# A linear cross attention rewritten as a pipeline over sequences, inside a four-layer decoder kernel

**Profiler page.** One profiled execution on the slowest core, in us unless ns is written; L12 is line 12 of the kernel. 1 busy time (PEld: TensorE's weight loads), 2 busy tenths in 40 slices (PEclk: granted clock), 3 DMA queues, 4 the chain that ended last, 5 costly groups with the idle time before them and its releaser, 6 DMA issues.

```text
span 2143.1 us, 31823 instructions
## 1 busy us (share of the span) xinstructions
PE 1858.4 (87%) x11438; PEld 1371.8 (64%) x11438; DVE 1491.2 (70%) x2537; ACT 1075.8 (50%) x2335; POOL 1080.2 (50%) x789
## 2 busy tenths in 40 slices
PE   7577789799899996899999999778888789787999
PEld 6111148545789874677777777667777655445887
DVE  5688853465754575777777776689999968575443
ACT  4444431344222265666666666467666656534443
POOL 2599940121790074755555554699999800012321
PEclk9689899589899999999999999999999899898999
DMA  4211001030400000100000001000000020000000
GB/s 160 47 35 35 0 1 60 18 158 0 178 1 1 1 23 29 50 24 1 1 1 1 1 1 40 20 1 1 1 1 28 1 81 1 1 0 1 6 9 8
DMA packets 22173, 54.96 MB, mean 26 GB/s; under 512 B 8463, under 2 KB 13752, under 8 KB 19592
## 3 DMA queue, kind: packets, MB, share of 16 engines
q1 hardware_dynamic: 22024, 53.01, 7.4%
HBM read 44.61 MB, written 1.05 MB: 21 GB/s over the span
## 4 chain that ended last, share of the span: by engine, by line
PE 55%; DVE 17%; POOL 12%; issue 8%; ACT 6%; SPq 1%; DMA 0%; DVEq 0%; POOLq 0%; ACTq 0%
POOL sbuf L1306 5%; PE psum L4138 4%; DVE sbuf L2282 3%; PE psum L4201 3%; PE psum L3492 2%; POOL sbuf L1314 2%; DVE psum L3104 1%; PE psum L4613 1%; POOL sbuf L1107 1%; PE psum L4634 1%; PE psum L4620 1%; PE psum L4298 1%; PE psum L4170 1%; PE psum L4186 1%; PE psum L4142 1%
## 5 line engine op out<-in xcount | busy, mean ns | idle before, releaser
L1306 POOL TENSOR_TENSOR sbuf<-sbuf 128x1035 f32<-128x1035 f32 x128 | 248.5, 1971 | 0.9 <-ACT sbuf L1940 0.9
L4298 PE MATMUL psum<-sbuf 128*128 128x128 f32 (+1 forms) x1024 | 146.0, 293 | 58.8 <-ACT sbuf L1967 43.3
L1967 ACT ACTIVATE sbuf<-sbuf 128x1001 f32<-128x1001 f32 (+1 forms) x128 | 141.9, 1139 | 96.1 <-DVE sbuf L3112 62.8
L4298 PEld LDWEIGHTS psum<-sbuf 128*128 128x128 f32 (+1 forms) x1024 | 126.9, 153 | 79.9 <-ACT sbuf L1967 60.2
L1261 POOL TENSOR_TENSOR sbuf<-sbuf 128x512 f32<-128x512 f32 x64 | 66.7, 1042 | 184.7 <-DVE sbuf L2976 184.7
L1107 POOL TENSOR_TENSOR sbuf<-sbuf 128x1024 f32<-128x1024 f32 x64 | 149.8, 2354 | 16.9 <-DVE sbuf L2282 16.9
L2282 DVE TENSOR_TENSOR_SCAN sbuf<-psum,sbuf 128x1024 f32<-128x1024 f32 x64 | 144.9, 2279 | 12.6 <-ACT psum L1427 7.4
L3440 PE MATMUL psum<-sbuf 96*128 96x512 bf16 x256 | 84.1, 441 | 74.8 <-DVE sbuf L2282 32.4
L1881 ACT ACTIVATE sbuf<-psum,sbuf 128x128 f32<-128x128 f32 x256 | 90.5, 365 | 107.3 <-DVE sbuf L2970 107.3
L1427 ACT ACTIVATE psum<-psum,sbuf 128x1016 f32<-128x1016 f32 x64 | 69.0, 1081 | 126.2 <-PE psum L3440 126.2
L3104 DVE SCALAR_TENSOR_TENSOR psum<-sbuf,psum 128x1024 f32<-128x1024 f32 (+1 forms) x96 | 122.3, 1274 | 9.8 <-PE psum L4288 2.2
(11 more groups left out here) (880 smaller groups left out, 5118.0 us busy)
## 6 DMA issues: line engine op xcount, KB each, us to landing
sbuf<-sbuf SPq DMA_DIRECT2D x42, 128.0 KB, 2.4
sbuf<-w_p_d SPq DMA_DIRECT2D x8, 512.0 KB, 3.8
sbuf<-w_qkv_d SPq DMA_DIRECT2D x3, 768.0 KB, 4.3
sbuf<-w_e_d SPq DMA_DIRECT2D x1, 2048.0 KB, 7.8
sbuf<-w_gu_d SPq DMA_DIRECT2D x1, 2048.0 KB, 9.5
sbuf<-w_gu_d SPq DMA_DIRECT2D x2, 1024.0 KB, 8.0
sbuf<-w_dn_d SPq DMA_DIRECT2D x1, 2048.0 KB, 15.9
sbuf<-w_q_d SPq DMA_DIRECT2D x1, 2048.0 KB, 8.0
```

Source lines behind the costliest of these rows:

```text
L1306: pool.tensor_tensor(P_r[g % 7][:, :, :], rows.unsqueeze(2).to_broadcast([128, 23, 45]), cols.unsqueeze(1).to_broadcast([128, 23, 45]), AL ...
L1967: act.activation(Q_r[g % 6][:, 0:w], Q_r[g % 6][:, 0:w], ACT.Silu, scale=q8_p[n % 2][:, h:h + 1]).then_inc(silu_done, 1)
L4298: last = pe.matmul(Gps[0:m, c, :], Q_r[g % 6][:, 128 * c:128 * c + m], ident[:, :], start=h == 0 and c % 4 == 0, stop=h == 7, skip_group_c ...
```

**Timings so far.**

| what | before |
|---|---|
| median of 3 runs | 2146.72 us (2143.25 to 2148.92) |
| profiled execution: own time; span | 2144.78 us; 2143.1 us |
| TensorE (PE) busy in the span | 1858.4 us, 87% |
| VectorE (DVE) busy | 1491.2 us, 70% |
| ScalarE (ACT) busy | 1075.8 us, 50% |
| GpSimd (POOL) busy | 1080.2 us, 50% |
| mean granted TensorE clock | 0.939 |
| 1854.0 to 1869.4 us (end of L3a): PE busy; granted clock | 10.44 of 15.4 us; 0.80 |
| 1892 to 1913 us (in L3x): PE, DVE, ACT busy; granted clock | 17.87, 14.71, 9.07 of 21 us; 1.00 |
| 1934 to 1956 us (end of L3x, first scores of L3f): PE busy; granted clock | 15.24 of 22 us; 0.77 |
| 1956 to 1972 us (first pass of L3f): PE busy; granted clock | 10.75 of 16 us; 0.79 |
| 1972 to 1990 us (second pass of L3f): PE busy; granted clock | 18.00 of 18 us; 1.00 |
| one VectorE reciprocal of 128x256 (L3237, L3272) | 1.74 to 1.75 us |
| one ScalarE activation of 128x128 from PSUM (L1881) | 0.365 us |
| one GpSimd addition of 128x512 (L1261) | 1.042 us |

**Reference program.**

```python
def _feature_map(x):
    return jnp.where(x > 0, x + 1.0, jnp.exp(x))
# query = layernorm(x), kv = ctx_2048; H = 16 heads of 16 features
q = query @ Wq.T
gate = jax.nn.sigmoid(query @ Wg.T + bg)
k, v = jnp.split(kv @ Wkv.T, 2, axis=-1)
q, k = _feature_map(q), _feature_map(k)
kv_summary = jnp.einsum('bhsd,bhse->bhde', k, v)
k_sum = k.sum(axis=-2)
z = 1.0 / (jnp.einsum('bhld,bhd->bhl', q, k_sum)[..., None] + 1e-6)
attn = jnp.einsum('bhld,bhde->bhle', q, kv_summary) * z
x = x + attn * gate @ Wo.T
```

**Patch.** L3x becomes a pipeline over single sequences, unrolled, with three sequences under way: in pass i TensorE projects the context of sequence i+2 and the queries and gates of i+1, and reads out sequence i and projects i-1. The query projection now gives features on the partitions, so two transposes (of the queries and of the gated result) are gone; the denominator is spread over the head's features by a matmul against 128 columns of ones. Quotient and gate are formed as exp(-(log(denominator) + softplus(-gate input))) on ScalarE and GpSimd, without a reciprocal. The normalization is applied on GpSimd instead of VectorE. The first sequences of L3x are issued inside the last steps of L3a's loop (p = 27 to 35); the constants, statistics, first projections of L3f are issued inside L3x's loop, and PSUM areas of L3f and L3x are laid out for that. Two loops with register counters (in L1a and L3x) become unrolled ones. Core of the diff:

```diff
-        L3f_S = view(psum, 0, [4, 2, 2, 128])
+        L3f_S = view(psum, 2048, [4, 2, 2, 128])
...
+        L3x_uTp = view(psum, 1024, [256])
+        L3x_Q = [view(psum, (1536, 3584)[p], [512]) for p in range(2)]
+        L3x_ND = [view(psum, (3072, 0)[p], [512]) for p in range(2)]
+        L3x_O = view(psum, 512, [256])
+        L3x_C = view(psum, 2560, [512])
+        L3x_S = view(psum, 2048, [512])
...
-            with act.Fori(0, 4) as b:
+            for b in range(4):
...
-                pool.tensor_scalar(ga_0[:, :], ga_0[:, :], 1.0, None, ALU.add).then_inc(L3x_pool_done, 1)
...
+            def L3x_unit(n):
+                pool.wait_ge(L3x_rstd_done, n + 1)
...
+                pool.tensor_scalar(L3x_ur[n % 2][:, :], x[:, n, :], L3x_st[:, n, 6:7], L3x_st[:, n, 9:10], ALU.subtract, ALU.mult).then_inc(L3x_u_done, 1)
+            def L3x_softplus(n):
+                pool.wait_ge(ln_done, L3x_start['ln'] + n + 1)
+                pool.tensor_tensor(L3x_e[n % 2][:, :, :], L3x_e[n % 2][:, :, :], L3x_g[n % 2][:, :, :], ALU.subtract).then_inc(osum_done, 1)
+            def L3x_logs(n):
+                pool.wait_ge(osum_done, L3x_start['osum'] + n + 1)
+                pool.wait_ge(ratio_done, L3x_start['ratio'] + n + 1)
+                pool.tensor_tensor(L3x_r[n % 2][:, :, :], L3x_r[n % 2][:, :, :], L3x_e[n % 2][:, :, :], ALU.add).then_inc(sum_done, 1)
...
+            L3x_unit(0)
+            L3x_unit(1)
+            for i in range(-1, 8):
+                if i < 7:
+                    L3x_softplus(i + 1)
+                if i < 5:
+                    L3x_unit(i + 3)
+                if i >= 0:
+                    L3x_logs(i)
+                if i == 5:
+                    L3f_residual(0)
...
+            def L3x_rstd(n):
+                act.wait_ge(L3x_stats_done, n + 1)
+                act.activation(L3x_st[:, n, 8:9], L3x_st[:, n, 7:8], ACT.Ln, bias=eps5[:, 0:1]).then_inc(L3x_lnvar_done, 1)
+                act.wait_ge(L3x_lnvar_done, n + 1)
+                act.activation(L3x_st[:, n, 9:10], L3x_st[:, n, 8:9], ACT.Exp, scale=-0.5).then_inc(L3x_rstd_done, 1)
+            def L3x_unTc(n):
+                act.wait_ge(L3x_uT_done, n + 1)
...
+                act.activation(L3x_unT[n % 2][:, :, :], L3x_uTp[:, :], ACT.Copy).then_inc(L3x_unT_done, 1)
+            def L3x_kexp(n):
+                act.wait_ge(clip_done, L3x_start['clip'] + n + 1)
+                act.activation(L3x_km[n % 2][:, :], L3x_km[n % 2][:, :], ACT.Exp).then_inc(expo_done, 1)
+            def L3x_vcopy(n):
+                act.wait_ge(clip_done, L3x_start['clip'] + n + 1)
...
+                act.activation(L3x_v[n % 2][:, :, 0:128], L3x_C[:, 256:512].rearrange('p (c e) -> p c e', c=2), ACT.Copy).then_inc(vc_done, 1)
+            def L3x_qexp(n):
+                act.wait_ge(oclip_done, L3x_start['oclip'] + n + 1)
+                act.activation(L3x_qm[n % 2][:, :], L3x_qm[n % 2][:, :], ACT.Exp).then_inc(oexpo_done, 1)
+            def L3x_gexp(n):
+                act.wait_ge(prep_done, L3x_start['prep'] + n + 1)
+                act.activation(L3x_e[n % 2][:, :, :], L3x_g[n % 2][:, :, :], ACT.Exp).then_inc(exp_done, 1)
+            def L3x_gln(n):
+                act.wait_ge(exp_done, L3x_start['exp'] + n + 1)
+                act.activation(L3x_e[n % 2][:, :, :], L3x_e[n % 2][:, :, :], ACT.Ln, bias=one[:, 0:1]).then_inc(ln_done, 1)
+            def L3x_dln(n):
+                act.wait_ge(oq_done, L3x_start['oq'] + n + 1)
+                act.activation(L3x_r[n % 2][:, :, :], L3x_ND[n % 2][:, 256:512], ACT.Ln, bias=eps6[:, 0:1]).then_inc(ratio_done, 1)
+            def L3x_rexp(n):
+                act.wait_ge(sum_done, L3x_start['sum'] + n + 1)
+                act.activation(L3x_r[n % 2][:, :, :], L3x_r[n % 2][:, :, :], ACT.Exp, scale=-1.0).then_inc(factor_done, 1)
...
+                if p in (29, 30, 31):
+                    L3x_rstd(p - 29)
+                if p == 32:
+                    L3x_kexp(0)
+                    L3x_vcopy(0)
+                    L3x_unTc(0)
+                if p == 34:
+                    L3x_qexp(0)
+                    L3x_gexp(0)
+                    L3x_gln(0)
+                if p == 35:
+                    L3x_kexp(1)
+                    L3x_vcopy(1)
+                    L3x_unTc(1)
...
+            for i in range(9):
+                if i < 6:
+                    L3x_kexp(i + 2)
+                    L3x_vcopy(i + 2)
+                    L3x_unTc(i + 2)
+                if i < 5:
+                    L3x_rstd(i + 3)
+                if i < 7:
+                    L3x_qexp(i + 1)
+                    L3x_gexp(i + 1)
+                    L3x_gln(i + 1)
+                if i < 8:
+                    L3x_dln(i)
+                    L3x_rexp(i)
+                if i == 3:
+                    act.wait_ge(const_done, L3f_start['const'] + 1)
+                    L3f_rstd(0, 1, 1)
+                if i == 4:
+                    L3f_rstd(1, 2, 2)
+                if i == 6:
+                    L3f_unT(0)
+                if i == 7:
+                    act.wait_ge(woa_done, 1)
+                    act.activation(L3f_woa[:, :, :], L3f_woap[:, :, :], ACT.Copy).then_inc(woac_done, 1)
+                    L3f_qTc(0)
...
+            def L3x_stats(n):
+                dve.wait_ge(resid_done, L3a_start['resid'] + n + 1)
+                dve.bn_stats(L3x_st[:, n, 0:6], x[:, n, :]).then_inc(L3x_bn_done, 1)
+                dve.wait_ge(L3x_bn_done, n + 1)
+                dve.bn_aggr(L3x_st[:, n, 6:8], L3x_st[:, n, 0:6]).then_inc(L3x_stats_done, 1)
+            def L3x_kmin(n):
+                dve.wait_ge(context_done, L3x_start['context'] + n + 1)
+                dve.tensor_scalar(L3x_km[n % 2][:, :], L3x_C[:, 0:256], 0.0, None, ALU.min).then_inc(clip_done, 1)
+            def L3x_kmap(n):
+                dve.wait_ge(expo_done, L3x_start['expo'] + n + 1)
+                dve.wait_ge(vc_done, L3x_start['vc'] + n + 1)
...
+                dve.scalar_tensor_tensor(L3x_k[n % 2][:, :, :], L3x_C[:, 0:256].rearrange('p (c e) -> p c e', c=2), 0.0, L3x_km[n % 2][:, :].rearrange('p (c e) -> p c e', c=2), ALU.max, ALU.add).then_inc(k_done, 1)
+            def L3x_blocks(n):
+                dve.wait_ge(summary_done, L3x_start['summary'] + n + 1)
...
+                dve.tensor_tensor(L3x_BD[n % 2][:, :].rearrange('p (a h e) -> p a h e', a=4, h=8), L3x_S[:, :].rearrange('p (a h e) -> p a h e', a=4, h=8), mask16[:, None, :].unsqueeze(3).to_broadcast([128, 4, 8, 16]), ALU.mult).then_inc(spread_done, 1)
+            def L3x_qmin(n):
+                dve.wait_ge(gate_done, L3x_start['gate'] + n + 1)
...
+                dve.tensor_scalar(L3x_qm[n % 2][:, :], L3x_Q[n % 2][:, 0:256], 0.0, None, ALU.min).then_inc(oclip_done, 1)
+                for c in range(2):
+                    last = dve.tensor_scalar(L3x_g[n % 2][:, c, :], L3x_Q[n % 2][:, 256 + 128 * c:384 + 128 * c], b_gx3[:, c:c + 1], 20.0, ALU.add, ALU.min)
+                last.then_inc(prep_done, 1)
+            def L3x_qmap(n):
+                dve.wait_ge(oexpo_done, L3x_start['oexpo'] + n + 1)
...
+                dve.scalar_tensor_tensor(L3x_q[n % 2][:, :, :], L3x_Q[n % 2][:, 0:256].rearrange('p (c e) -> p c e', c=2), 0.0, L3x_qm[n % 2][:, :].rearrange('p (c e) -> p c e', c=2), ALU.max, ALU.add).then_inc(qT_done, 1)
+            def L3x_quotient(n):
+                dve.wait_ge(factor_done, L3x_start['factor'] + n + 1)
...
+                dve.tensor_tensor(L3x_a[n % 2][:, :, :].rearrange('p c e -> p (c e)'), L3x_ND[n % 2][:, 0:256], L3x_r[n % 2][:, :, :].rearrange('p c e -> p (c e)'), ALU.mult).then_inc(norm_done, 1)
+            def L3x_resid(n):
+                dve.wait_ge(proj_done, L3x_start['proj'] + n + 1)
+                dve.tensor_tensor(x[:, n, :], L3x_O[:, :], x[:, n, :], ALU.add).then_inc(resid_done, 1)
...
-                dve.reciprocal(ga_0[:, :], ga_0[:, :])
-                dve.reciprocal(rd_0[:, :], rd_0[:, :]).then_inc(L3x_vector_done, 1)
...
+                if p == 27:
+                    for a in range(2):
+                        dve.memset(L3x_v[a][:, :, 128:256], 1.0)
+                if p in (28, 29, 30):
+                    L3x_stats(p - 28)
+                if p == 32:
+                    L3x_kmin(0)
+                if p == 33:
+                    L3x_kmap(0)
+                    L3x_qmin(0)
+                if p == 34:
+                    L3x_blocks(0)
+                    L3x_qmap(0)
+                if p == 35:
+                    L3x_kmin(1)
+                    L3x_kmap(1)
...
+            for i in range(9):
+                if i < 6:
+                    L3x_kmin(i + 2)
+                if i == 2:
+                    dve.memset(L3f_eps11[:, :], 1e-11)
+                    dve.tensor_reduce(L3f_mask2[:, :], mask16[:, :].rearrange('p (r h) -> p h r', r=4), AX.X, ALU.add)
+                    dve.tensor_copy(L3f_causal[:, :], causal[:, :]).then_inc(const_done, 1)
+                    for a in range(2):
```

(166 more changed lines are left out.)

302 lines of the change are left out of this document (31 added, 271 removed).

**Forecast.** TensorE's 6.9 us and a similar second cycle were taken to bound passes at 7.4 us. From 1873, six of 7.4, one of 6, two together 5.5, then 4 gave 1933, 23 us less: 2125 us, range 2116 to 2135.

**Effect.** The kernel now needs 1.0% less time.

| what | before | after |
|---|---|---|
| median, first comparison | 2145.11 us (4 runs) | 2124.38 us (4 runs), ratio 0.9899 [0.9882, 0.9916] |
| median, second comparison | 2149.51 us (10 runs) | 2127.77 us (6 runs), ratio 0.9905 [0.9881, 0.9929] |
| profiled execution, first comparison: own time; span | 2144.78; 2143.1 us | 2125.13; 2123.4 us |
| the stretch: last score maximum of L3a to first of L3f | 1853.56 to 1956.32: 102.8 us | 1860.19 to 1936.66: 76.5 us |
| the same, second profile of the kernel after | | 1855.91 to 1935.49: 79.6 us |

The change made the kernel 1.0% faster, about 21 us. The stretch that the change rewrites got 23 to 26 us shorter; the part behind it kept its length. In the first pair of profiles the part ahead of it was 6.6 us longer after the change, which hides a quarter of the gain there.

A forecast was written before the change was run, and what follows sets the result against it.

The forecast's parts named there:

- should end near 1873: End of L3a's tail, interleaved with sequences 0 and 1 of L3x, forecast near 1873 us.
- The passes: L3x's new loop, one pass a sequence, taken at 7.4 us each; before the change 8.3 us a sequence.
- TensorE's 6.9: TensorE's work per sequence in L3x: context 1.72, queries and gates 1.9, summary, readout, projection about 1.0 each, transposes 0.3 us.
- a second cycle: L3x's chain through VectorE, ScalarE and GpSimd in each pass, estimated about as long as TensorE's 6.9 us.
- three times 0.55: Three GpSimd operations in L3x's second cycle, claimed at about 0.55 us each.
- The seam: From L3x's end near 1929 us, L3f's key mask, value and scores need 4 us more to the first score maximum.
- the microsecond that was set aside there: L3f's later passes and unrolled L1a expected unchanged, perhaps a microsecond back for a later second normalization.
- The reciprocals of 1.75 us are gone.: In L3x, the reciprocals of 1.75 us were claimed to drop out; no separate gain was given.
- the sum: Forecast of the stretch: tail to 1873, passes to about 1929, 4 us more to 1933 instead of 1956.3; 23 us less.
- The loop with counters in L1a: L1a's loop, unrolled by the change, was expected to leave the time unchanged.
- The way to the other side: L3x: in-order queues join both cycles, TensorE waits every pass; 11 us a pass, 29 us more, near 2153 us; slower 0.03.

**Why the prediction was right.**

**The outcome.** 2125 us was predicted (range 2116 to 2135), 2124.38 measured, against 2145.11 before (ratio 0.9899, 95% interval 0.9882 to 0.9916); a second comparison gave 2127.77 against 2149.51. The cause is that the stretch from the last attention scores of L3a to the first of L3f shrank from 102.8 us to 76.5 in one profile and 79.6 in another. These two differ by the clock alone: 16 products at L3f's start took 2.03 us in one and 3.76 in the other, and up to there both took the same time. Three things add to the gain, here set against the slower of the two, since in the kernels without an end those products took 3.76 to 3.78 us as well. With the pipeline over sequences alone, its first sequences behind L3a and the start of L3f behind its end, the stretch was 92.8 us: 9.9 us come from the pipeline itself (how much of that from the two transposes less, how much from the sequences under way at once, no run separates). With only the first sequences taken out of L3a's tail again it was 90.0 us, so the front overlap is worth 10.4 us. With only the start of L3f taken out it was 82.0 us: 2.4 us. Whole-kernel medians on one chip agree in order (2127.77 with both overlaps, 2132.21, 2135.94, and 2136.27 with neither) but not in size: by them the two overlaps are worth 8.5 us and the pipeline 13 to 15. The part of the kernel ahead of the stretch ended anywhere within 9 us in eight profiles, so the medians cannot settle the split; each stretch but that of the kernel after is known from one profile.

**That it came within 1 us is luck in part.** The stretch was forecast at 79.4 us (1853.6 to 1933). In the first profile it came out 3.0 us shorter, and the part ahead of it, which happened to be 6.6 us longer, hid that; in the second it came out at 79.6, because the lower clock at L3f's start took back 3.1 us.

**L3a's tail, "should end near 1873", 17 us behind the last subtraction of a score maximum.** Better than said: from the end of that subtraction (1862.67 after) to the first context product of L3x's loop (1876.00) it took 13.3 us, as long as from the same point to the end of L3a's last residual before the change. I had added 4 us for the interleaved work; it went into TensorE's idle time, with 15.66 instead of 10.77 us of work in about 17.

**The passes, taken at 7.4 us, from TensorE's 6.9 and a second cycle of about the same length through VectorE, ScalarE and GpSimd.** Two in a row took 7.53 and 7.57 us, those ahead of them 6.26 to 8.25, and the second cycle set this, not TensorE. TensorE's own work was mis-sized by a little, 6.34 us and not 6.9. GpSimd's three operations were mis-sized more: 2.6 us and not three times 0.55, since the normalization takes 1.22 us there and each of the two others 0.72. Both could have been read before the change, since L3f has a normalization of the same form and an addition of that size on GpSimd (kernel before, GpSimd's timeline):

```profile
1944.66 1.23 POOL L1355 TENSOR_SCALAR sbuf<-sbuf 128x256 f32<-128x256 f32 x1 [5.39 <-DVE sbuf L3304]
1945.97 0.73 POOL L1357 TENSOR_TENSOR sbuf<-sbuf 128x256 f32<-128x256 f32 x1
```

With the normalization alone moved to VectorE, where the same form of operation takes 0.41 us, the pass fell to 6.34 us with no wait of TensorE, the stretch to 70.6 us, and the median to 2122.02 beside 2127.77. The two errors had opposite signs, which is why 7.4 came out: luck, and not a right sum.

**The seam, taken at 4 us from the last residual of L3x to L3f's first score maximum.** 3.8 us, against 14.4 before. From the first context product of L3x's loop to its last residual, 56.9 us were taken and 56 said. Behind the seam nothing changed, as said: 186.7 us to the end, 186.8 before; the microsecond that was set aside there was not needed.

**"The reciprocals of 1.75 us are gone."** True, and worth nothing by itself. With one 128x256 reciprocal per sequence put back in place of the logarithms the kernel took 2119.93 us, its pass 6.35 us: VectorE waits about 3.2 us in each pass as it stands, which has room for the 1.75, while GpSimd leaves the cycle.

**What the sum left out.** The TensorE clock. Before the change the granted clock was 0.77 in L3a's tail and 0.64 in the seam to L3f, where TensorE waited for about a third of the time: the first query and key projection of L3f took 3.79 us there, which takes 2.03 at full clock. After, it was 1.00 throughout the stretch in one profile, and in another the same projection took 3.76 us again, which cost 3.1 us. The sum took durations at full clock for the new passes and so included this part without naming it. The Trainium skill ("TensorE: Matmul & The Clock Gate", Part 1) says that the default state is throttled and activity releases the throttle, and that the moment of the change varies from run to run for one kernel; the first fits the 0.77 and 0.64 of the two stretches with waits beside 1.00 in the steady passes between them, the second the 3.76 and 2.03 us of one and the same kernel.

**The loop with counters in L1a** that became unrolled was worth at most 0.4 us. In the first profile the kernel after was late by 4.6 us on VectorE ahead of L1a and by 4.3 us at its end, the lag having come from unedited code between 287 and 402 us; in the second it was late by 0.1 us ahead of L1a and early by 0.3 us at its end.

**The way to the other side**, a chain of hand-overs that makes TensorE wait in every pass, at 11 us a pass, was real but mild: TensorE waited 0.45 to 1.68 us a pass, not the 3 to 4 that would have eaten the gain.

**What to carry to other kernels.**

Where a small stage stands between two pipelined ones, look first at its seams: TensorE worked 10.77 of 17.74 us in one and 10.36 of 14.37 us in the other, at a lowered clock, and the next stage's first items fit in there; the tail of the first grew by 0.6 us for it. Then close the loop on paper: list, for one pass, every hand-over from quotient back to quotient with the duration of each operation on the engine that is to do it, read from a row of that form on that engine; an operation given to GpSimd because GpSimd is idle sets the pass if it lies in that cycle. An expensive operation on an engine that waits can be the cheaper form, as the 1.75 us reciprocal with one product was against five shorter operations on two engines.

**What the runs showed of the hardware.**

- The same operation (128x256 float32, subtract and multiply by two per-partition values) took 1.22 us on GpSimd and 0.41 on VectorE; a two-input addition of that size took 0.72 us on GpSimd and 0.42 on VectorE, and adding one constant took 0.85 us on GpSimd in the kernel before. The Trainium skill ("GPSIMD Engine Reference", section 4.1) has one-input operations on GpSimd at roughly line rate and two-input ones about twice as slow as VectorE's; for the two-input form the trace comes near (0.72 against 0.42 us); the one-input form was the slower here, three times VectorE's 0.41 us, and the measurement decides.
- One kernel ran the same 16 products in 2.03 and in 3.76 us in two executions, behind the same waits of TensorE. Why the clock fell in one of them no row shows.
- The lead of about 1857 us, which no experiment touched, ended within 1853.6 to 1863.0 us over eight profiles; a change of 5 us can only be read in its own stretch.
